# A graph network of four layers: SP and ScalarE fetch spread columns row by row, GpSimd gathers the others

### What is the reference?

```python
h = maximum(layernorm(x), 0);  x = x + L0(h)      # three max pools
h = maximum(layernorm(x), 0);  x = x + L1(h)      # three rounds of graph attention
h = maximum(layernorm(x), 0);  x = x + L2(h)      # sum of messages, 2 edge types
h = maximum(layernorm(x), 0);  x = x + L3(h)      # sum of messages, 8 edge types

# L0, a pool (three of them, with linear layers in between); src, dst: 50000 edges sorted by dst
pooled = segment_max(h[src], dst)                  # rows of 256 floats, 3125 nodes
# L2, the first sum: messages are made per node and edge type, then picked by edge
msgs = where(rel == r, relu(relu(S @ W_r.T + b_r) @ W_r.T + b_r), msgs)   # S = feat[src], r = 0, 1
agg  = segment_sum(msgs, dst)
# L3, the second sum
hW  = einsum('nd,rde->rne', h, weight)
m   = segment_sum(hW[edge_type, src], dst)
```

### What was edited?

In every pool and sum seven columns (65, 116, ... 371) are no longer gathered by GpSimd. SP fetches each of their 128 rows with a transfer of its own, whose source row is an index that SP loads from SBUF into a register, 32 at a time; it issues ten such transfers ahead of each turn's store, from turn 1 on. In the two sums ScalarE fetches seven more columns (67, 118, ... 373) in the same way, as fast as it can, from the stage's start. The fetched columns land in places of their own (three in turn for SP in a pool, one for each column in a sum), and VectorE waits for all 128 rows before it folds one. The indices come as a new input `singles`; in the sums SP loads them at the stage's start and VectorE works out the tables' rows from them with two instructions on one partition.

```diff
--- before.py
+++ after.py
@@ -36,6 +36,10 @@
 TURNS = -(-TILES // 4)
 PICKED = list(range(37, TILES - 5, 12))
 QUADS = -(-BLOCKS // 4)
+BY_SP = [65 + 51 * i for i in range(7)]
+BY_ACT = [67 + 51 * i for i in range(7)]
+BITE = 32
+A_TURN = 10
 SPAD = 512
 CHUNKS = SPAD // P
 assert TILES <= SPAD and STEPS <= SPAD
...
@@ -103,7 +107,12 @@
     return PICKED if s[:2] == ("runs", "max") and s[2] > 1 else []
 
 
-def gnn_kernel(nc, edges, runs, picks, xN, weights, biases, bias_rows, out, table, table_rel, table_typ, stash, step_rows, prefix):
+def fetched_in(s):
+
+    return [] if s[0] != "runs" else BY_SP if s[1] == "max" else BY_SP + BY_ACT
+
+
+def gnn_kernel(nc, edges, runs, picks, singles, xN, weights, biases, bias_rows, out, table, table_rel, table_typ, stash, step_rows, prefix):
     PLAN = plan()
     with ExitStack() as ctx:
         def sb(name, shape, dt=F32):
...
@@ -235,6 +244,24 @@
         def run_slot(k):
 
             return flatC[:, k * D:(k + 1) * D]
+
+        singles_of = AM[0:1, 3840:9600].rearrange("o (a e) -> o a e", a=3)
+        single_src = {"max": Wfold[:].rearrange("p f c d -> p (f c d)")[0:1, 0:len(BY_SP) * P].bitcast(I32),
+                      "rel": singles_of[:, 0, 0:(len(BY_SP) + len(BY_ACT)) * P].bitcast(I32)}
+        single_src["typ"] = single_src["rel"]
+        single_type, single_f = (singles_of[:, a, 0:(len(BY_SP) + len(BY_ACT)) * P] for a in (1, 2))
+
+        def single_home(s, j):
+
+            if s[1] == "max":
+                k = BY_SP.index(j) % 3
+                return work[:, 1024 + k * D:1024 + (k + 1) * D] if s[2] == 1 else AM[:, 6400 + k * D:6400 + (k + 1) * D]
+            k = fetched_in(s).index(j)
+            return AM[:, k * D:(k + 1) * D]
+
+        def single_sem(j):
+
+            return BY_SP.index(j) % 3 if j in BY_SP else 3 + BY_ACT.index(j) % 2
 
         def halves(v):
             return v.rearrange("p (c e) -> p c e", c=K2)
...
@@ -393,7 +421,12 @@
 
         def columns(s, k, upto=TILES):
 
-            return sum(1 for j in range(k, upto, SLOTS) if j not in picked_in(s)) if k < SLOTS else 0
+            return sum(1 for j in range(k, upto, SLOTS) if j not in picked_in(s) + fetched_in(s)) if k < SLOTS else 0
+
+        def x_count(n, k, j=-1):
+
+            return 16 * sum({"start": 1, "attention": s[-1] == LAYERS - 1, "runs": P * sum(1 for f in fetched_in(s) if single_sem(f) == k)}.get(s[0], 0)
+                            for s in PLAN[:n]) + 16 * P * sum(1 for f in fetched_in(PLAN[n]) if single_sem(f) == k and f <= j)
 
         def own_bank(s, b):
 
...
@@ -440,6 +473,20 @@
         def part(b, a):
 
             return G[:, bass.ds(b, 1), a, :].rearrange("p o d -> p (o d)")
+
+        def fetch(eng, n, rows, js, free):
+
+            s = PLAN[n]
+            for i, j in enumerate(js):
+                if i >= free:
+                    eng.wait_ge(pooled, before(n, ("runs",)) * TILES + js[i - free] + 1)
+                for p in range(0, P, BITE):
+                    regs = nc.values_load_multi_w_load_instructions(
+                        single_src[s[1]][0:1, bass.ds(fetched_in(s).index(j) * P + p, BITE)], engines=(eng.engine,), min_val=0,
+                        max_val=rows.shape[0] - 1, skip_runtime_bounds_check_because="the indices are the graph's own")[1]
+                    for k in range(BITE):
+                        eng.dma_start(single_home(s, j)[p + k:p + k + 1, :], rows[bass.ds(regs[k], 1), :]).then_inc(x_in[single_sem(j)], 16)
+                        yield
 
         def block_regs(eng, s, count=RING):
 
...
@@ -489,7 +536,7 @@
                     m = before(n, ("runs",))
                     if s[1] == "max":
                         pool.wait_ge(tabled, 16 * PARTS * tables(n))
-                        pool.wait_ge(loaded, 16 * 6)
+                        pool.wait_ge(loaded, 16 * 7)
                     elif s[1] == "rel":
                         pool.wait_ge(rel_tabled[0], 16 * REL2 * 4)
                         pool.wait_ge(rel_tabled[1], 16 * REL2 * 2)
...
@@ -503,7 +550,7 @@
 
                             pool.wait_ge(written[g % TEAMS], 16 * (drained(n, g % TEAMS) + g // TEAMS))
                             pool.wait_ge(pooled, m * TILES + j - SLOTS + 5)
-                        if j in picked_in(s):
+                        if j in picked_in(s) + fetched_in(s):
                             continue
                         pool.indirect_dma_start(
                             run_slot(k), None, src,
...
@@ -553,6 +600,7 @@
                         sp.dma_start(X[:, TRS * k:TRS * (k + 1), :], xN[:, TRS * k:TRS * (k + 1), :]).then_inc(x_in[k], 16)
                     for a, part_in in enumerate((load_int[:, 0], load_int[:, 1], run_idx["max"][:], load_int[:, 2], load_int[:, 3])):
                         sp.dma_start(part_in, runs[a]).then_inc(loaded, 16)
+                    sp.dma_start(single_src["max"], singles[0:1, 0:len(BY_SP) * P]).then_inc(loaded, 16)
                     sp.dma_start(bias[:], biases).then_inc(loaded, 16)
 
                     sp.wait_ge(rows_ready, 1)
...
@@ -582,7 +630,26 @@
                         load_row("slb", 1)
                     grid = prefix[0:TILES * P].rearrange("(p j) d -> p j d", j=TILES)
                     far = 0
+                    if s[1] == "rel":
+                        sp.wait_ge(rel_tabled[0], 16 * REL2 * 4)
+                        sp.wait_ge(rel_tabled[1], 16 * REL2 * 2)
+                    elif s[1] == "typ":
+                        for k in range(WIDES):
+                            sp.wait_ge(wided[k], 16 * (len(range(k, BLOCKS, WIDES)) + (3 if k == (BLOCKS - 1) % WIDES else 0)))
+                    if s[1] != "max":
+                        kind = 1 if s[1] == "rel" else 2
+                        sp.dma_start(single_src[s[1]], singles[0:1, :]).then_inc(loaded, 16)
+                        sp.dma_start(single_type.bitcast(I32), singles[kind:kind + 1, :]).then_inc(loaded, 16)
+                    one_by_one = fetch(sp, n, {"max": table, "rel": table_rel, "typ": table_typ}[s[1]], BY_SP, 3)
                     for g in range(TURNS):
+                        if g == 1 and s[1] == "max":
+                            sp.wait_ge(loaded, 16 * 7)
+                            sp.wait_ge(tabled, 16 * PARTS * tables(n))
+                        elif g == 1:
+                            sp.wait_ge(singles_known, 1 if s[1] == "rel" else 2)
+                        if g >= 1:
+                            for _ in range(A_TURN):
+                                next(one_by_one, None)
                         while far < len(picked_in(s)) and picked_in(s)[far] // 4 - 10 <= g:
                             if far >= 3:
                                 sp.wait_ge(quad_made, QUADS * (picks_before(n) + far - 2))
...
@@ -896,6 +963,9 @@
                     act.sem_inc(stage_done, 1)
                 elif s == ("runs", "rel"):
                     begin(act, n)
+                    act.wait_ge(singles_known, 1)
+                    for _ in fetch(act, n, table_rel, BY_ACT, 2):
+                        pass
                     funcs = (("i", ACT.Sigmoid), ("g", ACT.Tanh), ("o", ACT.Sigmoid))
 
                     def take_ends(b):
...
@@ -990,6 +1060,11 @@
                                     cell(q + 2)
                     act.wait_ge(wide_out, 4 * BLOCKS)
                     act.sem_inc(stage_done, 1)
+                elif s == ("runs", "typ"):
+                    begin(act, n)
+                    act.wait_ge(singles_known, 2)
+                    for _ in fetch(act, n, table_typ, BY_ACT, 2):
+                        pass
 
 
         @block.tensor
...
@@ -1727,6 +1802,13 @@
                                 V.tensor_tensor(X[:, b, :], PS[:, b % 2, 0:D], X[:, b, :], ALU.add).then_inc(mm_out, 1)
                                 yield
 
+                    if not most:
+                        dve.wait_ge(loaded, 16 * (9 if s[1] == "rel" else 11))
+                        if s[1] == "rel":
+                            link(V.scalar_tensor_tensor(single_f, single_type.bitcast(I32), float(NODES), single_src["rel"], ALU.mult, ALU.add))
+                        else:
+                            link(V.scalar_tensor_tensor(single_f, single_src["typ"], float(REL8), single_type.bitcast(I32), ALU.mult, ALU.add))
+                        V.tensor_copy(single_src["rel"], single_f).then_inc(singles_known, 1)
                     work_inside = inside()
                     for j in range(TILES):
                         k = j % SLOTS
...
@@ -1734,6 +1816,11 @@
                         if j in picked_in(s):
                             dve.wait_ge(picked, picks_before(n) + PICKED.index(j) + 1)
                             fresh = PS[:, (2, 5)[PICKED.index(j) % 2], 0:D]
+                        elif j in fetched_in(s):
+                            g = j // 4
+                            dve.wait_ge(written[g % TEAMS], 16 * (drained(n, g % TEAMS) + g // TEAMS))
```

(13 more changed lines are left out.)

### What did one profiled run look like?

The page is one execution under the profiler, slowest core; times in us unless marked ns, Lnnn a source line. Parts: engine busy times, 40 slices in busy tenths (PEclk is TensorE's granted clock), DMA queues, the critical chain, the costliest instruction groups (busy, mean ns, idle before and its releaser), DMA issues.

```text
span 4986.2 us, 64715 instructions
## 1 busy us (share of the span) xinstructions
PE 2982.6 (60%) x15422; PEld 2143.8 (43%) x15422; DVE 2841.3 (57%) x8700; ACT 1726.1 (35%) x4725; POOL 3220.1 (65%) x3289
## 2 busy tenths in 40 slices
PE   3121289967898788888888788788800007962100
PEld 2021167756776655556555565556700003431000
DVE  7754334445444788887877888787443331124433
ACT  1000169955788443335333353333400003420000
POOL 4767677766767377774777747775067772027776
PEclk7555599988999899999999999999955558985555
DMA  5656566656666333333333333333166662246665
GB/s 182 201 170 223 193 207 225 220 189 199 205 212 220 130 103 104 104 104 96 103 103 104 100 96 104 103 104 93 43 231 207 207 208 83 101 145 206 207 207 191
DMA packets 280170, 776.97 MB, mean 156 GB/s; under 512 B 64641, under 2 KB 103810, under 8 KB 275842
## 3 DMA queue, kind: packets, MB, share of 16 engines
q0 software_dynamic: 157104, 429.21, 30.6%
q1 hardware_dynamic: 122706, 343.62, 18.0%
HBM read 455.64 MB, written 316.93 MB: 155 GB/s over the span
## 4 chain that ended last, share of the span: by engine, by line
PE 25%; POOL 15%; DMA 10%; issue 8%; DVE 5%; ACT 2%; DVEq 1%; POOLq 0%; ACTq 0%; SPq 0%
POOL HC L508 11%; PE PS L1314 8%; PE PS L1306 5%; PE PS L1240 3%; DMA X<-table,idx_src 3%; PE PS L1008 3%; DMA HC<-table,idx_src 3%; DMA HC<-table_rel,run_rel 2%; DMA HC<-table_typ,run_typ 2%; POOL HC L484 2%; POOL X L484 1%; DVE work L1931 1%; PE PS L1295 1%; PE PS L1403 1%; PE PS L1202 1%
## 5 line engine op out<-in xcount | busy, mean ns | idle before, releaser
L1744 DVE SCALAR_TENSOR_TENSOR HC<-HC,run_rst 128x256 f32<-128x256 f32 x1890 | 916.6, 485 | 1185.6 <-DMA HC<-table,run_max 519.6
L508 POOL DMA_INDIRECT HC<-table,run_max x1113 | 1090.4, 980 | 449.0 <-issue 310.2
L484 POOL DMA_INDIRECT HC<-table,idx_src x648 | 644.1, 994 | 353.4 <-DMA table<-B 156.9
L1115 PE MATMUL PS<-AM,ring 128*128 128x256 f32 x3000 | 729.9, 400 | 101.9 <-ACT ring L718 57.7
L484 POOL DMA_INDIRECT X<-table,idx_src x600 | 603.6, 1006 | 182.8 <-issue 128.9
L1115 PEld LDWEIGHTS PS<-AM,ring 128*128 128x128 f32 x3000 | 581.7, 199 | 249.9 <-DVE HC L1744 105.5
L1306 PE MATMUL PS<-AM,work 128*128 x3744 | 647.8, 284 | 18.4 <-DVE score L1931 17.2
L1987 DVE SCALAR_TENSOR_TENSOR HC<-HC,fcol,PS 128x257 f32 x1248 | 586.2, 470 | 95.9 <-PE PS L1314 83.9
L508 POOL DMA_INDIRECT HC<-table_typ,run_typ x391 | 377.2, 965 | 395.7 <-DMA table_typ<-HC 276.9
L1148 PE MATMUL PS<-ident,HC 128*128 128x128 f32 x10 | 3.4, 445 | 997.2 <-DVE HC L1744 997.2
L508 POOL DMA_INDIRECT HC<-table_rel,run_rel x391 | 376.2, 962 | 288.9 <-DMA table_rel<-AM 170.1
(11 more groups left out here) (261 smaller groups left out, 4386.7 us busy)
## 6 DMA issues: line engine op xcount, KB each, us to landing
prefix<-HC SPq DMA_DIRECT2D x485, 512.0 KB, 3.2
table_typ<-HC SPq DMA_DIRECT2D x18, 1024.0 KB, 3.8
HC<-table,run_max POOLq DMA_INDIRECT x1113, 3.1
HC<-table,idx_src POOLq DMA_INDIRECT x648, 2.8
X<-table,idx_src POOLq DMA_INDIRECT x600, 2.8
HC<-table_rel,run_rel POOLq DMA_INDIRECT x391, 2.8
HC<-table_typ,run_typ POOLq DMA_INDIRECT x391, 2.8
table_typ<-AM SPq DMA_DIRECT2D x6, 1024.0 KB, 3.8
```

The lines of the kernel that those rows point to most:

```text
L484: pool.indirect_dma_start(held(t)[:, 0:D], None, table, bass.IndirectOffsetOnAxis(ap=idx_src[:, t:t + 1], axis=0)).then_inc(landed[t % AHE ...
L508: pool.indirect_dma_start(run_slot(k), None, src, bass.IndirectOffsetOnAxis(ap=run_idx[s[1]][:, j:j + 1], axis=0)).then_inc(landed[k], 16)
L1115: last = nc.tensor.matmul(PS[:, (2, 5)[c % 2], 0:D], quads[:, (QUADS * x + g) % 4, b % 4, :], A[:, b, :], start=(b == 0), stop=(b == BLOCK ...
L1744: V.scalar_tensor_tensor(run_slot(k), run_slot((j - 1) % SLOTS), run_rst[:, j:j + 1], fresh, fade, join).then_inc(pooled, 1)
```

### How long did it take before?

| what | value |
|---|---|
| time, median of 3 runs | 4987.89 us (4982.12 to 4999.5) |
| time of the profiled execution | 4987.96 us |
| its span in the profile | 4986.2 us |
| PE busy | 2982.6 us (60%) |
| DVE (VectorE) busy | 2841.3 us (57%) |
| ACT (ScalarE) busy | 1726.1 us (35%) |
| POOL (GpSimd) busy | 3220.1 us (65%) |
| DMA queue of GpSimd, q0 | 157104 packets, 429.21 MB |
| DMA queue of SP, q1 | 122706 packets, 343.62 MB |

### What did the forecast say?

GpSimd's gathers were taken to bound the pools and sums: 49 fewer at 1.267 us save 62 us, giving 4926 us; 14 us back for late stores and rows makes 4940 us, range 4916 to 5090.

### What happened to the run time?

Slower: a run takes 4.3% more time than it did.

| | before | with the change |
|---|---|---|
| time, median of 8 runs | 4987.4 us | 5205.15 us (5198.25 to 5212.97) |
| ratio | 1 | 1.0432, 95% interval 1.0421 to 1.0443 |
| span of the profiled execution | 4986.2 us | 5200.7 us |

The account below looks back on a forecast made before the run.

Parts of the forecast that it names:

- GpSimd's gathers pace the pools and sums: Three pools and two sums: gathers set the pace at 1.267 us apiece, so 49 fewer save 62 us.
- A turn leaves SP about 0.1 us a row for the index load and the address: SP's stream: room beside ten rows and a store in a 4.58 us turn; 0.42 us a row just fits.
- The 14 us that the sum gave back: Allowance in the forecast for late stores and rows: 14 us set against the saving from fewer gathers.
- The strongest way to the other side: SP's rows at 0.5 us: 5.3 us a turn, about 516 us a stage, 5165 us; chance of slower 0.32.
- ScalarE's rows, at 0.42 us each, keep ahead of the folds: Sums' main loop, ScalarE idle: 128 rows at 0.42 us, 54 us a column, keep ahead of the 51-column spacing.

### Why the prediction missed: SP's price for a row

**Main cause.** SP issues in order, and besides the new one-row transfers it issues the store of every four finished columns (a turn), which frees GpSimd's slots. With the change SP needs 5.55 us for each turn in the sums (ten rows 4.41 us, their share of the index loads 0.75 us, a store 0.4 us) and some 5.7 us in the second and third pool (0.13 us more for the picked columns' indices), while GpSimd's gathers, at 1.267 us apiece, would need only 4.9 and 4.6 us. The stages then run at SP's pace, 519 to 538 us from first fold to last whatever is gathered, and together they are 208.9 us longer, of 214.5 us that the span grew. The second and third pool lost most, 76 and 62 us; the first pool, which took 5.3 us a turn before, lost only 15. Both late stores (GpSimd waited 342 us for them) and late rows (VectorE waited 284 us) come of that pace; what each alone would cost is not shown.

- *GpSimd's gathers pace the pools and sums, 1.267 us apiece, so 49 fewer are worth 62 us.* Right in the main, and a little too large. With the 49 columns gathered by nobody the kernel took 0.9892 of the time before (0.9872 to 0.9912), 54 us less. The sums gave 14.7 and 16.1 us of gathering time and the second pool 8.5; the first and third pool gave only 1.1 and 3.7.
- *A turn leaves SP about 0.1 us a row for the index load and the address, and 0.42 us a row just fits.* This is the step that failed, and it is a term that was mis-sized. The transfer itself took 0.297 us of SP's time with the gap behind it, as assumed (0.302). The index load and the address took 0.22 us a row in place of 0.1: 0.144 us for two register instructions and 0.075 us for the row's share of the loads. A row so cost 0.516 us, 23% over 0.42. The limit was 0.447 us in the sums (a turn of 4.87 us less 0.4 us for a store, over ten rows) and 0.405 us in the second and third pool (4.58 us less 0.4 and 0.13), where not even the estimate fitted once a store is taken with its gaps; so 0.1 us a row decided between 47 us faster and 218 us slower. The 14 us that the sum gave back for late stores and rows came to some 270 us, the 218 us lost and the 54 us that fewer gathers are worth. The step was put to the test: with the 32 indices loaded and turned into addresses once a stage, and all row transfers in place, the kernel took 4989.55 us against 4998.15 us of the kernel before on that chip. This takes the loads and the address instruction away together, so it doesn't say what either alone decides.
- *How the price of a load could have been read.* The kernel before already loads registers from SBUF in its attention layers: 16 of them in a load, on TensorE and VectorE. The prediction didn't use these lines of its trace (duration min/median/max in ns):

```profile
L446 PEldq TENSOR_LOAD <-blk x78: 1101/1107/1295, 1756.5 to 3435.9; - x78
L446 DVEq TENSOR_LOAD <-blk x78: 1095/1099/1357, 1783.9 to 3477.2; - x78
```

  1.10 us for 16 is 0.069 us a register; SP's median of 2.14 us for 32 is 0.067. That and a bare issue of 0.32 us, as for a store, leave 0.06 us for two register instructions and the gaps, before the row is above the limit in the sums. The Trainium skill, page "DMA: Bandwidth & Descriptors", section "Latency and other measured facts", gives a floor of about 600 ns for such a load. Both loads here lie above it, and no run here loads few enough registers to show the floor.
- *The strongest way to the other side: 0.5 us a row, about 516 us a stage, 5165 us.* This is in the main what happened, at 0.516 us a row, 519 to 538 us a stage and 5205 us. It was named and priced, but the range ended at 5090 us, below the rival's own time, although its chance was put at about three in ten.
- *ScalarE's rows, at 0.42 us each, keep ahead of the folds.* They did, with less room than the sum had. With ScalarE's fetches alone the kernel took 0.9975 of the time before (0.9966 to 0.9985), with the stores on time. But a row cost ScalarE 0.49 us: 62 us a column, where the folds took about 63 us from one such column to the next, so it kept the lead that it had from the start and hardly gained on the folds.
- *Contention of the row transfers with the gathers* was not in the sum, and isn't the cause. The gathers' median is 946 ns in both traces. With five columns of SP's at seven rows a turn, ScalarE's part unchanged, the kernel took 0.9911 of the time before (0.9895 to 0.9928), 44 us off, near the 49 us of the 39 gathers that it saves, though the sums' gathers took 4.0 us to land where they had taken 2.8. Where SP and ScalarE issued rows with the indices loaded once a stage, a stretch of the first sum had SP's row issues at 0.40 to 0.44 us in place of 0.24, and VectorE waited some 20 us for late rows in each sum; why the rows slowed stays open.

### What carries over to other kernels?

When work moves to an engine's instruction stream that also does a timed duty (here the stores that free the slots), add up that stream for one period, with register loads, address instructions and gaps, and compare it with the period at its new, shorter length; with SP below the limit (five columns, seven rows a turn) the move was worth 44 us here, above it (seven columns, ten rows a turn) it cost 218 us. If the sum lands within a tenth of the limit, both outcomes are likely, and the range has to hold both. Look in the trace for any instruction of the same kind on another engine before estimating its price.

### What did the runs show of the hardware?

- A load of registers from SBUF costs about 0.067 us a register on SP, as on TensorE and VectorE: 2.14 us for 32, 1.10 us for 16 (medians; the mean of SP's 140 loads was 2.44 us). On ScalarE in the changed kernel the median for 32 was 2.76 us.
- A transfer of one row of 1 KB occupies SP's stream for 0.228 us (median); with the register instructions and gaps rows follow each other every 0.41 us in the median and 0.44 us in the mean. A store of 128 partitions takes 0.32 us and a load of 16 partitions 0.302 us: 128 rows cost SP's stream only 0.09 us more than one, so rows are dear when they are issued one by one. The Trainium skill, page "DMA: Bandwidth & Descriptors", section "Anatomy of one DMA — SWDGE (gpsimd) path", says of GpSimd's path that many descriptors can be emitted before the added cost shows. These three kinds of transfer show the like on SP's path, though they differ in more than their size.
